# Dense identity products at three stage entries, and routed experts split into 128-row and 64-row products

## The diff under test

Products of the identity with a full 128-row operand, whose results nothing reads, are put at three entries: 36 of 128 columns ahead of attention, 12 of 256 columns ahead of dispatch and of the neighbourhood's first loop, and three more ahead of each of the first six tiles or pairs of those two. GpSimd's four bias tables of the neighbourhood are all made at the last two pairs of tiles instead of two of them at the first two.

The routed experts cut the 192 input values into 128 and 64 instead of 96 and 96. The 64-row remainder of the first half of the slots lies on partitions 0 to 63, that of the second half on 64 to 127, with the weights' last 64 rows (and the gains') stored twice; the load of one expert's first weights grows from 768 to 1024 KB. The products of one block of hidden units go to four banks, gate and up for both halves, in the order of their shapes: the four of 128 rows, then the four of 64 rows; blocks alternate between banks 0 to 3 and 4 to 7. The transposes of the next expert are split around the first half of the output products, and loops over experts are unrolled.

```diff
-        w13 = [sb(f"w13{b}", [HALF, 2, 2 * EH]) for b in range(2)]
+        w13 = [sb(f"w13{b}", [128, 2, 2 * EH]) for b in range(2)]
...
-        zT = [sb(f"zT{b}", [HALF, 2, CAPP]) for b in range(2)]
+        zTa = [sb(f"zTa{b}", [128, CAPP]) for b in range(2)]
+        zTb = [sb(f"zTb{b}", [128, HS]) for b in range(2)]
...
         def attention_pe(pe):
+            pe.wait_ge(s_y, T)
+            for _ in range(36):
+                nc.tensor.matmul(bank[2][:, 0:128], ident, ident, start=True, stop=True)
             pe.wait_ge(s_cbi, 16)
...
+        def dense(times, to):
+            for _ in range(times):
+                nc.tensor.matmul(bank[to][:, 0:256], ident, w1s[0][:, 0:256], start=True, stop=True)
+
         def dispatch_pe(pe):
+            pe.wait_ge(s_w1[0], 16)
             pe.wait_ge(s_ph, 1)
             pe.wait_ge(s_brg, T)
             for c in range(2):
                 last = nc.tensor.matmul(bank[7][0:HALF, 0:NE], ones[0:HALF, 0:HALF], phisq[:, c, :], start=(c == 0), stop=(c == 1))
             last.then_inc(s_phn, 1)
+            dense(12, 5)
             pe.wait_ge(s_ph, 5)
 
             def transpose_x(t, q):
                 b = q % 2
+                if isinstance(t, int) and t < 6:
+                    dense(3, 5)
                 pe.wait_ge(s_hn, T + t + 1)
...
-                todo = {0: [2], 1: [3], T // 2 - 1: [0, 1]}.get(p, []) if isinstance(p, int) else []
+                todo = {T // 2 - 2: [2, 3], T // 2 - 1: [0, 1]}.get(p, []) if isinstance(p, int) else []
                 for v in todo:
                     pool.wait_ge(s_nin, 48)
                     nc.gpsimd.tensor_tensor(bias[v][:], near[v == 3][0:TP], masks[0:TP, v, :].unsqueeze(1).to_broadcast([TP, NHN, KW]), ALU.add).then_inc(s_nb, 1)
 
-            over_tiles(pool, [(0, add_normalized), (0, tables)], T // 2)
+            for p in range(T // 2):
+                add_normalized(p, p % 2)
+                tables(p, p % 2)
...
+            def dense_near(times):
+                for _ in range(times):
+                    nc.tensor.matmul(bank[5][:, 0:256], ident, cc[:, 0:256], start=True, stop=True)
+
+            dense_near(12)
+
             def transpose_h(p, b):
+                if isinstance(p, int) and p < 6:
+                    dense_near(3)
                 pe.wait_ge(s_hn, 2 * T + 2 * p + 2)
...
-                    pool.wait_ge(s_zT, 4 * e - 4)
+                    pool.wait_ge(s_zT, 3 * e - 3)
...
         def routed_pe(pe):
-            def transposes(e, b):
-                pe.wait_ge(s_zr[b], 8 * SJ * (e - b) + 16 * SJ)
+            def transposes_a(e):
+                b = e % 2
+                pe.wait_ge(s_zr[b], 16 * SJ * (e // 2 + 1))
+                if e:
+                    pe.wait_ge(s_zc[1], 2 * e)
+                    pe.wait_ge(s_sg, 8 * e - 2)
                 for g in range(2):
-                    for c in range(2):
-                        if after(e, 1) or g:
-                            pe.wait_ge(s_zc[c], 2 * e + g)
-                        for j in range(SJ // 2):
-                            last = nc.tensor.transpose(bank[c][0:HALF, j * SP_:(j + 1) * SP_], zr[b][:, g * SJ // 2 + j, c * HALF:(c + 1) * HALF], ident[0:SP_, 0:SP_])
-                        last.then_inc(s_zT, 1)
-
-            def gate_up(e, b):
-                pe.wait_ge(s_w13[b], 8 * (e - b) + 16)
-                for half in range(2):
-                    for c in range(2):
-                        pe.wait_ge(s_zc[c], 2 * e + half + 1)
-                    for m in range(EH // 128):
-                        k = half * (EH // 128) + m
-                        if after(e, 1) or k >= 2:
-                            pe.wait_ge(s_hT, 8 * e + k - 1)
-                        for part in range(2):
-                            at = part * EH + m * 128
-                            for c in range(2):
-                                last = nc.tensor.matmul(bank[2 + 2 * (m % 2) + part][:, 0:HS], w13[b][:, c, at:at + 128], zT[b][:, c, half * HS:(half + 1) * HS], start=(c == 0), stop=(c == 1))
-                            last.then_inc(s_gu, 1)
-
-            def outputs(e, b):
-                pe.wait_ge(s_w2r[b], 8 * (e - b) + 16)
-                for j in range(SJ):
-                    pe.wait_ge(s_hT, 8 * e + 4 * (j * 2 // SJ + 1))
-                    if after(e, 1) or j >= 2:
-                        pe.wait_ge(s_yc[j % 2], SJ // 2 * e + j // 2)
-                    for m in range(EH // 128):
-                        last = nc.tensor.matmul(bank[6 + j % 2][0:SP_, 0:ED], hT[:, m, j * SP_:(j + 1) * SP_], w2r[b][:, m, :], start=(m == 0), stop=(m == EH // 128 - 1))
-                    last.then_inc(s_yp, 1)
-
-            over_tiles(pe, [(1, gate_up), (0, transposes), (1, outputs)], EX)
+                    for j in range(SJ // 2):
+                        last = nc.tensor.transpose(bank[g][:, j * SP_:(j + 1) * SP_], zr[b][:, g * SJ // 2 + j, 0:128], ident[0:SP_, 0:SP_])
+                    last.then_inc(s_zT, 1)
+
+            def transposes_b(e):
+                b = e % 2
+                pe.wait_ge(s_zc[0], e + 1)
+                for j in range(SJ // 2):
+                    for g in range(2):
+                        last = nc.tensor.matmul(bank[0][64 * g:64 * g + 64, j * SP_:(j + 1) * SP_], zr[b][:, g * SJ // 2 + j, 128:ED], ident[0:SP_, 0:SP_], start=True, stop=True)
+                last.then_inc(s_zT, 1)
+
+            def gate_up(e):
+                b = e % 2
+                pe.wait_ge(s_w13[b], 16 * (e // 2 + 1))
+                pe.wait_ge(s_zc[0], e + 1)
+                pe.wait_ge(s_zc[1], 2 * e + 2)
+                for m in range(EH // 128):
+                    to = 4 * (m % 2)
+                    for part in range(2):
+                        if m >= 2:
+                            pe.wait_ge(s_hT if part else s_sg, 8 * e + 2 * m - 2)
+                        elif m == 0 and part and e:
+                            pe.wait_ge(s_yc[0], SJ // 2 * e)
+                            pe.wait_ge(s_yc[1], SJ // 2 * e)
+                        at = part * EH + m * 128
+                        for half in range(2):
+                            nc.tensor.matmul(bank[to + 2 * part + half][:, 0:HS], w13[b][:, 0, at:at + 128], zTa[b][:, half * HS:(half + 1) * HS], start=True, stop=False)
+                    for part in range(2):
+                        at = part * EH + m * 128
+                        for half in range(2):
+                            rows = slice(64 * half, 64 * half + 64)
+                            nc.tensor.matmul(bank[to + 2 * part + half][:, 0:HS], w13[b][rows, 1, at:at + 128], zTb[b][rows, :], start=False, stop=True).then_inc(s_gu, 1)
+
+            def output(e, j):
+                b = e % 2
+                pe.wait_ge(s_w2r[b], 16 * (e // 2 + 1))
+                pe.wait_ge(s_hT, 8 * e + 7 + j // (SJ // 2))
+                if j >= 2:
+                    pe.wait_ge(s_yc[j % 2], SJ // 2 * e + j // 2)
+                for m in range(EH // 128):
+                    last = nc.tensor.matmul(bank[2 + j % 2][0:SP_, 0:ED], hT[:, m, j * SP_:(j + 1) * SP_], w2r[b][:, m, :], start=(m == 0), stop=(m == EH // 128 - 1))
+                last.then_inc(s_yp, 1)
+
+            transposes_a(0)
+            transposes_b(0)
+            for e in range(EX):
+                gate_up(e)
+                if e + 1 < EX:
+                    transposes_a(e + 1)
+                for j in range(SJ // 2):
+                    output(e, j)
+                if e + 1 < EX:
+                    transposes_b(e + 1)
+                for j in range(SJ // 2, SJ):
+                    output(e, j)
...
+            def silu(e):
                 for k in range(8):
-                    act.wait_ge(s_gu, 16 * e + 2 * k + 1)
-                    if after(e, 1) or k >= 2:
+                    m, half = k // 2, k % 2
+                    act.wait_ge(s_gu, 16 * e + 4 * m + half + 1)
+                    if e or k >= 2:
...
+            def store_za(e):
+                b = e % 2
+                dve.wait_ge(s_zT, 3 * e + 2)
+                if e >= 2:
+                    dve.wait_ge(s_gu, 16 * (e - 1))
+                nc.vector.tensor_scalar(zTa[b][:, HS:CAPP], bank[1][:, 0:HS], Cc["gain"][:, e:e + 1], None, ALU.mult).then_inc(s_zc[1], 1)
+
+            def store_zb(e):
+                b = e % 2
+                dve.wait_ge(s_zT, 3 * e + 3)
+                if e >= 2:
+                    dve.wait_ge(s_gu, 16 * (e - 1))
+                nc.vector.tensor_scalar(zTb[b][:], bank[0][:, 0:HS], Cc["gain"][:, EX + e:EX + e + 1], None, ALU.mult).then_inc(s_zc[1], 1)
+
+            def hidden(e):
                 for k in range(8):
-                    half, m = k // 4, k % 4
+                    m, half = k // 2, k % 2
                     dve.wait_ge(s_sg, 8 * e + k + 1)
-                    dve.wait_ge(s_gu, 16 * e + 2 * k + 2)
-                    if after(e, 1):
+                    dve.wait_ge(s_gu, 16 * e + 4 * m + 2 + half + 1)
```

(113 more changed lines are left out.)

## The program it belongs to

```python
h = tok(x)                               # layernorm, 768 -> 192, layernorm, class token, positions
h = h + linear_attention(layernorm(h))   # 4 heads of 64, causal, elu + 1 features, sigmoid gate
h = h + soft_moe(layernorm(h))           # 64 experts with one slot each per image
h = h + neighbourhood(layernorm(h))      # 192 -> 96, two 1x1 products, gelu, 5 x 5 window attention, 96 -> 192
h = h + routed(layernorm(h))             # 8 experts, top 2, capacity 740
...
# soft_moe: dispatch is a softmax over an image's tokens, combine one over the 64 slots
xs = einsum("bmd,bmnp->bnpd", xn, d)
h = gelu(einsum("bnpd,ndh->bnph", xs, w1) + b1)
ys = einsum("bnph,nhd->bnpd", h, w2) + b2
y = einsum("bnpd,bmnp->bmd", ys, c)
...
# routed: rows gathered by expert, 192 -> 2 x 512 -> 192
z = 2.0 * buf
z = z * rsqrt(mean(z * z, axis=-1, keepdims=True) + EPS) * norm_w[:, None, :]
g, u = split(einsum("ecd,ehd->ech", z, w13), 2, axis=-1)
y = buf + einsum("ech,edh->ecd", silu(g) * u, w2)
```

## Baseline

| | before |
|---|---|
| median of three runs | 1119.67 us (1112.85 to 1121.09) |
| profiled execution, own time | 1121.94 us |
| its span in the trace | 1120.0 us |
| busy: TensorE, VectorE, ScalarE, GpSimd | 951.7, 528.6, 323.8, 312.6 us |
| chain that ended last, by engine | PE 67%, DMA 12%, DVE 9%, issue 6%, POOL 2%, ACT 2% |

### Its profile

One profiled execution on the slowest core, in us unless ns is written; L12 is line 12 of the kernel. 1 busy time (PEld: TensorE's weight loads), 2 busy tenths in 40 slices (PEclk: granted clock), 3 DMA queues, 4 the chain that ended last, 5 costly groups with the idle time before them and its releaser, 6 DMA issues.

```text
span 1120.0 us, 18357 instructions
## 1 busy us (share of the span) xinstructions
PE 951.7 (85%) x5804; PEld 664.2 (59%) x5804; DVE 528.6 (47%) x1712; ACT 323.8 (29%) x908; POOL 312.6 (28%) x308
## 2 busy tenths in 40 slices
PE   6667999968999998887769899996575999999990
PEld 5555777746664555554545467774563777777670
DVE  5983678864443232222753368864672222222210
ACT  1332233323343322222122256662201222222210
POOL 3881000000000000000042045541017277677444
PEclk9995899975557999999975579996556999999995
DMA  8778000000002999995350000000205244544222
GB/s 253 218 271 346 1 0 0 0 1 1 1 1 80 419 423 422 422 424 215 104 141 1 0 1 2 0 2 8 60 3 140 53 83 82 83 80 74 35 22 21
DMA packets 64187, 125.82 MB, mean 112 GB/s; under 512 B 26910, under 2 KB 47184, under 8 KB 54912
## 3 DMA queue, kind: packets, MB, share of 16 engines
q1 hardware_dynamic: 34176, 115.69, 28.8%
q0 software_dynamic: 29952, 9.36, 6.4%
HBM read 112.83 MB, written 11.98 MB: 111 GB/s over the span
## 4 chain that ended last, share of the span: by engine, by line
PE 67%; DMA 12%; DVE 9%; issue 6%; POOL 2%; ACT 2%; SPq 1%; DVEq 0%; POOLq 0%; ACTq 0%
PE bank L1747 14%; DMA ys<-eo 10%; PE bank L1757 6%; PE bank L738 4%; PE bank L743 3%; PE bank L1432 3%; PE bank L909 2%; PE bank L1518 2%; PE bank L1048 2%; PE bank L927 2%; PE bank L1442 2%; PE bank L1458 2%; PE bank L774 1%; PE bank L907 1%; PE bank L925 1%
## 5 line engine op out<-in xcount | busy, mean ns | idle before, releaser
L1747 PE MATMUL bank<-zT,w 96*128 96x372 f32 x512 | 161.8, 477 | 0.0
L1156 POOL MEMSET xg<- 96x74 f32 x1 | 0.2, 157 | 478.0 <-PE bank L1130 478.0
L1747 PEld LDWEIGHTS bank<-zT,w 96*128 96x128 f32 x512 | 97.4, 191 | 61.0 <-issue 0.5
L1692 POOL DMA_INDIRECT out_dram<-yr,put x48 | 105.7, 2203 | 90.0 <-issue 62.0
L1803 DVE TENSOR_TENSOR hT<-sg,bank 128x372 f32<-128x372 f32 x64 | 34.7, 542 | 126.4 <-PE bank L1747 126.4
L1678 POOL DMA_INDIRECT zr<-z_rows,take x48 | 66.5, 1385 | 85.4 <-issue 83.9
L990 DVE COPY eh<-bank 128x384 f32<-128x384 f32 x32 | 17.8, 558 | 119.4 <-PE bank L1026 119.4
L1048 PE MATMUL bank<-w2s,eg 128*64 128x192 f32 x768 | 69.4, 330 | 0.0
L1776 ACT ACTIVATE sg<-bank 128x372 f32<-128x372 f32 x64 | 30.7, 480 | 128.0 <-PE bank L1747 128.0
L715 PE MATMUL bank<-wtok_g,xT 128*111 128x192 f32 x264 | 47.9, 332 | 20.9 <-DVE y L628 20.9
L1757 PE MATMUL bank<-w2r,hT 128*124 128x192 f32 x384 | 63.7, 326 | 0.0
(11 more groups left out here) (277 smaller groups left out, 1801.0 us busy)
## 6 DMA issues: line engine op xcount, KB each, us to landing
w1s<-in_w_dram SPq DMA_DIRECT2D x32, 1152.0 KB, 12.6
w2s<-in_w_dram SPq DMA_DIRECT2D x32, 1152.0 KB, 14.7
xt<-in_x_dram SPq DMA_DIRECT2D x22, 336.0 KB, 3.9
xT<-in_xT_dram SPq DMA_DIRECT2D x22, 333.0 KB, 3.6
w<-in_w_dram SPq DMA_DIRECT2D x8, 768.0 KB
ys<-eo SPq DMA_DIRECT2D x64, 48.0 KB, 9.3
w2r<-in_w2r_dram SPq DMA_DIRECT2D x8, 384.0 KB
e<-ys SPq DMA_DIRECT2D x21, 96.0 KB, 2.0
```

Source lines behind the costliest of these rows:

```text
L1692: nc.gpsimd.indirect_dma_start(rows_out, bass.IndirectOffsetOnAxis(ap=put[:, k:k + 1], axis=0), yr[e % 2][:, j, :], None, bounds_check=OUT ...
L1747: last = nc.tensor.matmul(bank[2 + 2 * (m % 2) + part][:, 0:HS], w13[b][:, c, at:at + 128], zT[b][:, c, half * HS:(half + 1) * HS], start= ...
```

## Measured

The kernel now needs 6.8% less time.

The changed kernel takes 1043.95 us (median of four runs, 1037.14 to 1045.61) against 1119.33 us for the kernel before, timed beside it: a ratio of 0.9325, 95% interval 0.9269 to 0.9381. The profiled execution took 1044.56 us and its trace spans 1042.8 us. The mean granted clock rose from 0.840 to 0.909.

What follows compares the result with a forecast made beforehand. TensorE was taken to bound all four places, so its savings come off the span: attention 10, dispatch 27, neighbourhood 20, routed experts 28, sum 85 us, less a few for the clock; 1040 us predicted, between 1012 and 1080.

Steps and rivals of the forecast that it cites:

- the neighbourhood's term: Neighbourhood's first 11 pairs, some 54 us: save about 20 us net of added products, which partly fill idle time.
- the routed one: Eight routed experts: overlapping 64-row passes take each expert from 29.9 to about 26 us, about 28 us in all.
- the dispatch term: Dispatch's 22 tiles at 4.1 us: full clock brings them to 2.9 us with waits between engines, about 27 us less.
- the few us taken off: Any one of the stages: the clock may fall back there, so a few us come off the 85 us sum.
- Attention, 10 us forecast: Attention's entry, 95 to 120 us: dense products bring the clock up, saving half of it less the start, about 10 us.
- The strongest way to the other side: Clock stays at 0.5, dense products cost some 0.86 us each, 64-row passes save nothing: about 1145 us; slower given 0.03.
- GpSimd: Routed experts: twelve indirect transfers per expert, 21.5 us plus issue gaps, close under the new period of about 26 us.

## Looking back

### Why the prediction was nearly right, and where a term was mis-sized

The kernel got 77 us shorter in the traces, 1120.0 to 1042.8, for two separate reasons. The dense products at three entries gave TensorE its full clock early: dispatch lost 29.4 us (104.9 to 75.5), the neighbourhood's first loop 11.3 (2.0 of them from the moved bias tables), attention's entry 10.6. The routed experts lost 25.2 us because their 64-row products now run two at a time. With only dispatch's dense products left out the kernel took 1067.87 us and dispatch was back at 104.9 us at a granted clock of 0.50; with both halves' remainders read from the same partitions (the second half then lacks its own), so that nothing could overlap, the kernel took 1086.55 us.

The forecast was 1040 us: 10 + 27 + 20 + 28 = 85 us, less a few for a clock that falls back somewhere. Measured were 1043.95 us, and 10.6 + 29.4 + 11.3 + 25.2 us in these four places. That the total came so close is in part luck: the neighbourhood's term was 8.7 us too large and the routed one 2.8, the dispatch term 2.4 too small, and the few us taken off covered more than half of what remained.

Two things are not shown. Without any dense product five runs took 1069.37 to 1093.45 us, so in some executions more than 20 us came back without them, at a mean clock of 0.859 or 0.854 instead of 0.831, and no trace shows where. And no run put other products in place of the identity's, so what it is about them that raises the clock stays open.

- **Attention, 10 us forecast, 10.6 measured.** The step was that half of the slow stretch would go, less the start. The entry's dense products take 9.93 us and delay the first transpose by 2.6, and the slow tiles (3.68 us for the query and key products) became fast ones (1.95). No run left these products out alone; the trace without any dense products has the 242.2 us to dispatch's first product again, against 231.4.
- **Dispatch, 27 forecast, 29.4 measured.** The step was 22 tiles at 2.9 us instead of 4.1. It is 2.31 us per tile once the added products have ended, and some 3.6 while they run, so the size came out about right from two errors. Its slow clock was not a matter of idle time: without its dense products TensorE was busy 20.00 of 20 us at a granted clock of 0.50. The Trainium skill, in "TensorE: Matmul & The Clock Gate" (Part 1, What's actually happening), says that the throttled state is the default and that activity releases it. The run with the dense products agrees with that, and the run without them adds that being busy all the time by the profile's rows does not promise the full clock: dispatch ran from 240 to 320 us at 0.50. Nor do the dense products always hold it: with the same products in dispatch its stretch took from 75.4 to 80.8 us in other runs, and where it took 80.8 the clock fell once more between them.
- **The neighbourhood, 20 forecast, 11.3 measured: the mis-sized term.** The step was that a loop of some 54 us saves about 20, as the added products partly fill idle time. The loop is longer, 63.6 us from its first transpose to its first value product (569.26 to 632.81), and a pair went from 5.29 us to 3.01 without added products, 25 us for 11 pairs. Three things took most of it back. The products ahead of the first pair, 6.71 us long, delay its transpose by 3.7 us (7.4 instead of 3.7 behind combine). The next five pairs, with three more each, take 4.29 us instead of 3.01, some 6 us on the path: TensorE was busy 9.47 of 10 us there, with little idle time to fill. And the clock fell back at 566 us, before the loop had ended; where it held, in three other runs, the stretch took 49.2 to 50.0 us instead of 55.9, some 6 us less. What is left are the 9.3 us that the dense products gave (65.2 us without them); the other 2.0 came from the moved tables (67.2 to 65.2). Whether the clock falls differs between kernels whose loop is the same, and what decides it stays open. It may differ between executions of one kernel too: the changed kernel's own runs lie between 1037.14 us at a mean clock of 0.917 and 1045.61 at 0.911, and only the one of 1044.56 us was traced.
- **The moved tables** were left out of the sum. Moving them off the start took away a wait of 3.8 us there, and put two of them beside the last pair's normalizing, which then took 3.18 us instead of 0.66; the net is the 2.0 us above. With all four tables behind the last pair it took 0.66 again and the kernel 1040.39 us, not told apart from 1043.95. The Trainium skill, in "SBUF — State Buffer" (Who interferes with whom), says that VectorE and GpSimd share a pair of ports, which the one that issues first holds for its whole instruction. By the same section a `tensor_scalar` can take that pair when its operands allow a two-port mode. The two traces agree with such a wait: the longest of these operations took 2.25 us instead of 0.37 beside a table of some 2.2 us.
- **The routed experts, 28 forecast, 25.2 measured.** The mechanism and the price per expert were right: about 16.4 us of gate and up products were forecast and 16.4 measured, an expert at about 26 and at 26.19 us. Within the 16.4 us two errors cancel: the forecast put a block's 64-row passes at 5 where the same passes one after another are 8, and changes of shape at nothing. The runs show 0.20 us for each change (2.70 against 2.50 us for eight 128-row passes), and, taking that off, some 1.25 us are left of the 1.45 for the eight 64-row passes, half of 2.50. What the term left out are the ends of the stage. The first expert starts 1.0 us later behind its transposes, and its first eight passes take 4.50 us instead of 2.50 at a clock that is still low (0.62 from 805 to 810 us), where the kernel before lost 0.5 us; the last one, with no next transposes to fill in, waits 1.35 us for its activation and product before the output products. That equal shapes are put side by side matters twice. Alternating 128 and 64 rows lost the overlap and cost 24 further changes, 4.7 us per expert, and the kernel took 1140.99 us. The Trainium skill, in "TensorEngine Tiling (Array Packing)" (Key Properties), says that different tiles can load weights and multiply in parallel and that a change of mode drains the engine. 1.45 us for a block's 64-row passes, against 2.70 where both halves used the same partitions, agrees with the first, and the 0.20 us per change with the second.
- **The strongest way to the other side**, 1145 us, asked for a clock that stays down and 64-row passes in a row. Neither happened in the changed kernel, but each was reached by one edit: the clock by removing the dense products, the rows by using one row half twice. Its 25 us were too few for what it named: 60 products of 256 columns at 0.86 us are 52 us, and it gave no reason why half of that should fall into idle time.
- **GpSimd** was named as close under the new period. It works 25.2 of the 26.2 us (six additions at 2.5, six gathers at 1.7) and has about 1 us left per expert, so a still faster TensorE would meet it at once.

### What to carry to other kernels

Read the granted clock stage by stage before counting operations: a stage that shows TensorE busy all the time at 0.50 can have time to give. Here some 16 us of dense products at dispatch's entry, partly in idle time, took 29 of its 105 us away, but products that stand inside a loop already full on TensorE are paid for. When a contraction does not divide by 128, try the full 128 rows and put the remainders of two independent halves on different partition halves: here 128 + 64 took 26.19 us per expert against 29.88 for 96 + 96, as long as the 64-row products stood next to each other; the same products alternated took 35.63. A term's size should be checked on the two ends of a pipeline as well as on its period.

### What the runs showed of the hardware that was not expected

A 64-row pass that has no neighbour in the other row half costs as much as a 128-row pass (2.70 us for eight of each); with such a neighbour eight take 1.45 us, half as long once the change of shape is taken off. A change between the two shapes costs about 0.20 us (0.82 against 0.625 us per product). TensorE ran the gate and up products of a whole routed expert in alternating shapes, busy 48.96 of 49 us, at a granted clock of 0.50, where the grouped order, behind the same routing stage, was at full speed after its first eight passes (4.50 us, then 2.70 for the next eight of the same shape).
